# The router's work for five of eight pairs inside the last two steps of the attention loop, with scales and offset applied to logits

### What is the reference?

```python
h = concatenate([tok(x), txt(x_txt)], axis=1)          # 16 x 177 x 192
h = h + attn(layernorm(h))                             # test-time-trained heads
u = layernorm(h)                                       # the residual that the FFN gets
x = layernorm(u) * gamma + beta                        # its own normalisation
logits = x @ router_w                                  # 192 -> 8
topw, topi = top_k(softmax(logits), 2)                 # weights rescaled to sum to 1
y = sum over the two experts e of w_e * (silu(x @ w1[e]) @ w2[e])
return h + u + y
```

### Which lines change?

The constants of the second normalisation no longer act on the rows that the router sees. The router's weights are multiplied by gamma once; the logits are made from the rows of the first normalisation, and then multiplied by the second scale of their row, and the product of beta and the router's weights is added. For the first five pairs (tiles 0 to 14) the statistics, both scales, the first normalisation, the transposes, the logits, the rows for the table, the residual and their stores move into steps 6 and 7 of the attention loop; transposes and logits stand where filler matmuls stood. The second product for the table goes from VectorE to GpSimd. The routing stage keeps the last three pairs, and its two choices take 15 and 9 tiles where they took 18 and 6. In the front stage several semaphores become one, with the same order of work.

```diff
 # attention stage, GpSimd
+                def second_norm(t):
+                    pool.wait_ge(xu_ready, t + 1)
+                    if t == 0:
+                        pool.wait_ge(r2_ready, 1)
...
+                    nc.gpsimd.tensor_tensor(rxs[:, t % 2, :, 0:DM], xu[:, t], r2[:, 3 * t:3 * t + 3].unsqueeze(2).to_broadcast([P, 3, DM]),
+                                            MUL).then_inc(xs_ready, 1)
...
+                for t in range(EARLY):
+                    second_norm(t)
 # attention stage, ScalarE
                     nc.scalar.activation(sqo[:], ps[:, OI:OI + 3, 0:DM], ACT.Square).then_inc(o_squared, 1)
+                    if isinstance(t, int) and t == PAIRS - 1:
+                        take_routed(3)
                     act.wait_ge(varo_ready, t + 1)
...
+                def norm_routed(t):
...
+                    for k in range(3):
+                        last = nc.scalar.activation(xu[:, t, k], h[:, 3 * t + k], ACT.Identity, bias=rshift[:, 3 * t + k:3 * t + k + 1],
+                                                    scale=r1[:, 3 * t + k:3 * t + k + 1])
+                    last.then_inc(xu_ready, 1)
+                def take_routed(t):
...
+                    act.wait_ge(rT_ps, t + 1)
...
+                    nc.scalar.copy(ft_hi[:, t % 2], psb[:, c:c + N3])
+                    nc.scalar.copy(ft_lo[0:LO, t % 2], psb[0:LO, c + 512:c + 512 + N3]).then_inc(ft_ready, 1)
...
+                    if isinstance(t, int) and t == PAIRS - 2:
+                        act.wait_ge(gathered, 2)
+                        nc.scalar.activation(r1[:, known], h_mv[:, known, 1], ACT.Sqrt, bias=eps5[:]).then_inc(std1, 1)
                     outer(t, u)
...
+                    if isinstance(t, int) and t == PAIRS - 2:
+                        act.wait_ge(v2_ready, 1)
+                        nc.scalar.activation(r2[:, known], r2[:, known], ACT.Sqrt, bias=eps5[:]).then_inc(std2, 1)
+                        norm_routed(0)
+                        norm_routed(1)
+                        take_routed(0)
+                        norm_routed(2)
+                        take_routed(1)
+                        norm_routed(3)
+                        take_logits(0)
+                        norm_routed(4)
+                        take_routed(2)
+                        take_logits(1)
                 schedule(act, before, step)
+                take_logits(2)
+                take_routed(4)
+                take_logits(3)
+                take_logits(4)
 # attention stage, VectorE: step(t, u)
                     if more(t, 1):
                         normalised(t + 1)
+                    if isinstance(t, int) and t == PAIRS - 2:
+                        gather_statistics(range(EARLY))
                     new_weights(t, u)
...
                     if more(t, 1):
                         sums(t + 1, 1 - u)
+                    else:
+                        residual(3)
+                        residual(4)
+                        dve.drain()
+                    if isinstance(t, int) and t == PAIRS - 2:
+                        gather_statistics(range(EARLY, EARLY + 1))
+                        first_rates()
+                    if isinstance(t, int) and t == PAIRS - 1:
+                        gather_statistics(range(PAIRS - 2, PAIRS - 1))
                     outer(t, u)
+                    if isinstance(t, int) and t == PAIRS - 2:
+                        second_rates()
...
                     add(t, u)
+                    if isinstance(t, int) and t == PAIRS - 2:
+                        residual(0)
+                        residual(1)
+                        residual(2)
 # attention stage, TensorE: step(t, u)
                         queries(t + 1, 1 - u, x_after=more(t, 2))
                     else:
-                        keep_warm(2)
+                        turn_routed(2)
+                        logits(1)
                     outer(t, u)
                     if more(t, 2):
                         inner(t + 2, u)
+                    elif more(t, 1):
+                        keep_warm(3)
                     else:
-                        keep_warm(3)
+                        turn_routed(3)
+                        logits(2)
                     back(t, u)
                     if more(t, 2):
                         inner_rest(t + 2, u)
+                    elif more(t, 1):
+                        turn_routed(0)
+                        turn_routed(1)
                     else:
-                        keep_warm(1)
+                        turn_routed(4)
                     project(t, u)
+                    if isinstance(t, int) and t == PAIRS - 2:
+                        logits(0)
                 schedule(pe, before, step)
-                keep_warm(2)
+                logits(3)
+                logits(4)
 # routing stage, ScalarE
+                nc.scalar.activation(r1[:, new], h_mv[:, new, 1], ACT.Sqrt, bias=eps5[:]).then_inc(std1, 1)
...
+                normalise(0)
+                normalise(1)
+                nc.scalar.activation(r2[:, new], r2[:, new], ACT.Sqrt, bias=eps5[:]).then_inc(std2, 1)
+                take_x(0)
+                normalise(2)
+                take_x(1)
+                take_x(2)
 # routing stage, VectorE
+                    nc.vector.tensor_tensor(logit[:, c], logit[:, c], of_tiles(r2[:, c]), MUL)
+                    dve.drain()
+                    nc.vector.tensor_tensor(logit[:, c], logit[:, c], bias[:].unsqueeze(1).to_broadcast([P, n, EXP]), ADD)
+                    dve.drain()
                     for k, (x, oh) in enumerate(((logit, oh1), (rest, oh2))):
...
+                choose(slice(0, 3 * EARLY))
+                for n in range(len(LATE)):
+                    take_logits(n)
+                dve.drain()
+                choose(slice(3 * EARLY, TILES))
 # routing stage, TensorE
+                keep_warm(1)
+                pe.wait_ge(padded, 3)
+                nc.tensor.matmul(psb[:, BIAS:BIAS + EXP], beta_hi[:], raw_hi[:], start=True, stop=False)
+                nc.tensor.matmul(psb[:, BIAS:BIAS + EXP], beta_lo[:], raw_lo[:], start=False, stop=True).then_inc(bias_ps, 1)
...
+                transposes(0)
+                keep_warm(1)
+                transposes(1)
+                logits(0)
+                keep_warm(1)
+                transposes(2)
+                logits(1)
+                logits(2)
                 keep_warm(3)
```

More of the change, by code:

```diff
@@ L140, in front_stage @@
                 sem(n) for n in ("x_ready", "xT_ps", "xT_ready", "q_ps", "q_squared", "ss_ready", "nrm_ready", "qe_ready", "sums_mm"))
[L141 to L142 removed]
+            small_ps, small_out = sem("small_ps"), sem("small_out")
             out_ps, out_done = sem("out_ps"), sem("out_done")
@@ L227, in _ @@
                 masked(3, 1)
[L228 to L243, removed]
+                nc.gpsimd.memset(eps6[:], 1e-6).then_inc(basics, 1)
+                pool.wait_ge(basics, 8)
+                nc.gpsimd.memset(gram[:], 0.0).then_inc(basics, 1)
+                pool.wait_ge(basics, 9)
+                nc.gpsimd.memset(new[:], 0.0).then_inc(basics, 1)
+                pool.wait_ge(basics, 10)
+                nc.gpsimd.memset(pick[:, 0], 0.0).then_inc(basics, 1)
+                pool.wait_ge(basics, 11)
+                nc.gpsimd.memset(pick[0:1, 0], -1.0).then_inc(basics, 1)
+                pool.wait_ge(basics, 12)
+                nc.gpsimd.memset(pick[:, 1], 1.0).then_inc(basics, 1)
+                pool.wait_ge(basics, 13)
+                nc.gpsimd.memset(pick[0:1, 1], 0.0).then_inc(basics, 1)
+                pool.wait_ge(basics, 14)
+                nc.gpsimd.memset(wall_lo[LO:LOA, 0:DM], 0.0).then_inc(basics, 1)
+                pool.wait_ge(basics, 15)
                 pool.wait_ge(con_in, 16)
@@ L462, in _ @@
                                                           den[r, 2:3], kept[r], MUL, ADD)
-                last.then_inc(new_ready, 1)
+                last.then_inc(small_out, 1)
                 add_chunks(7)
@@ L677, in attention_stage @@
             keys_ps, z_read = sem("keys_ps"), sem("z_read")
+            EARLY = 5
+            rxs = sb("rxs", [P, 2, 3, ROW])
+            ft_hi, ft_lo = sb("ft_hi", [P, 2, N3]), sb("ft_lo", [P, 2, N3])
+            w_in, gathered, std1, v2_ready, std2, r2_ready, routed = (
+                sem(n) for n in ("w_in", "gathered", "std1", "v2_ready", "std2", "r2_ready", "routed"))
+            xu_ready, xs_ready, res_ready, rT_ps, ft_ready, logit_ps, logit_out = (
+                sem(n) for n in ("xu_ready", "xs_ready", "res_ready", "rT_ps", "ft_ready", "logit_ps", "logit_out"))
+            known = slice(0, 3 * EARLY + 3)
             zcol, tcol = slice(DM, 2 * DM), slice(2 * DM, ALLC)
@@ L705, in _ @@
                 sp.wait_ge(zeroed, 16)
+                for t in range(EARLY):
+                    sp.wait_ge(xs_ready, 2 * t + 2)
```

(123 more changed lines are left out.)

188 lines of the change are left out of this document (91 added, 97 removed).

### What did one profiled run look like?

The page is one execution under the profiler, slowest core; times in us unless marked ns, Lnnn a source line. Parts: engine busy times, 40 slices in busy tenths (PEclk is TensorE's granted clock), DMA queues, the critical chain, the costliest instruction groups (busy, mean ns, idle before and its releaser), DMA issues. The chain is left out here.

```text
span 650.4 us, 11231 instructions
## 1 busy us (share of the span) xinstructions
PE 597.5 (92%) x3548; PEld 500.2 (77%) x3549; DVE 389.1 (60%) x959; ACT 274.5 (42%) x551; POOL 232.2 (36%) x213
## 2 busy tenths in 40 slices
PE   6799899999989999998889677999999999999993
PEld 2455468893767888884558465999999999999993
DVE  4486669662558888887545795455455555544430
ACT  1323432032355555532066054655555555555530
POOL 6520433001000000000010074467777777777753
PEclk9999999997989999999978789999999999999997
DMA  6996000008930000000044001123333233332100
GB/s 152 236 245 176 25 1 1 0 2 266 271 149 1 1 1 1 0 1 0 0 141 142 1 1 31 35 47 51 52 49 49 43 46 49 49 49 42 35 12 1
DMA packets 25629, 39.84 MB, mean 61 GB/s; under 512 B 7002, under 2 KB 21294, under 8 KB 25214
## 3 DMA queue, kind: packets, MB, share of 16 engines
q1 hardware_dynamic: 12750, 26.03, 14.2%
q0 software_dynamic: 12288, 11.88, 10.9%
q10 hardware_dynamic: 560, 1.55, 0.9%
HBM read 28.86 MB, written 10.54 MB: 61 GB/s over the span
## 5 line engine op out<-in xcount | busy, mean ns | idle before, releaser
L1569 POOL DMA_INDIRECT out_h<-exp_ys,exp_into x60 | 107.0, 1783 | 60.3 <-DVE exp_ys L1666 46.5
L1729 PE MATMUL ps<-all_room,exp_hT 128*128 x720 | 121.8, 326 | 0.0
L1729 PEld LDWEIGHTS ps<-all_room,exp_hT 128*128 128x128 f32 x720 | 116.3, 190 | 0.0
L1613 ACT ACTIVATE exp_hT<-ps 128x512 f32<-128x512 f32 x90 | 53.7, 598 | 105.0 <-PE ps L1716 104.9
L1559 POOL DMA_INDIRECT exp_xs<-table,exp_row x60 | 62.3, 1039 | 25.2 <-issue 17.4
L1211 POOL MEMSET route_rt_lo<- 64x8 f32 x1 | 0.1, 99 | 174.1 <-POOLq L1791 174.1
L1716 PE MATMUL ps<-exp_xA_hi,exp_wA_hi 128*128 128x256 f32 x180 | 54.7, 304 | 0.4 <-DVE exp_xB L1655 0.4
L1716 PE MATMUL ps<-exp_xB,exp_wB_lo 128*128 128x256 f32 x180 | 50.9, 283 | 0.0
L1716 PE MATMUL ps<-exp_xB,exp_wB_hi 128*128 128x256 f32 x180 | 50.9, 283 | 0.0
L1716 PE MATMUL ps<-exp_xA_lo,exp_wA_hi 128*128 128x256 f32 x180 | 50.8, 282 | 0.0
L1716 PE MATMUL ps<-exp_xA_hi,exp_wA_lo 128*128 128x256 f32 x180 | 50.7, 282 | 0.0
(11 more groups left out here) (375 smaller groups left out, 1365.6 us busy)
## 6 DMA issues: line engine op xcount, KB each, us to landing
all_room<-in_fw SPq DMA_DIRECT2D x1, 4608.0 KB, 36.5
all_room<-in_win SPq DMA_DIRECT2D x8, 480.0 KB, 30.4
all_room<-in_w SPq DMA_DIRECT2D x5, 720.0 KB, 14.8
all_room<-in_fw SPq DMA_DIRECT2D x1, 3072.0 KB, 13.0
all_room<-in_fw SPq DMA_DIRECT2D x2, 1536.0 KB, 23.0
table<-route_xs SPq DMA_DIRECT2D x8, 289.5 KB, 2.8
out_h<-all_h SPq DMA_DIRECT2D x16, 96.0 KB
front_later<-early_tok ACTq DMA_DIRECT2D x4, 378.0 KB
```

The costliest lines, as they stand in the source:

```text
L1569: pool.indirect_dma_start(out=acc, out_offset=bass.IndirectOffsetOnAxis(ap=into[:, u, k:k + 1], axis=0), in_=ys[:, u, k], in_offset=None, ...
L1613: nc.scalar.activation(hT[:, u, 2 * b:2 * b + 2], psb[:, HC + 512 * b:HC + 512 * b + 512].rearrange("p (c n) -> p c n", c=2), ACT.Silu).th ...
L1729: last = nc.tensor.matmul(psb[:, y:y + DM], hT[:, u, c, P * k:P * k + P], down_w[:, ds(e, 1), c].rearrange("p a d -> p (a d)"), start=(c = ...
```

### What were the times without the change?

| what | value |
| --- | --- |
| median of 3 runs | 650.36 us (648.4 to 652.3) |
| time of the profiled execution | 652.23 us |
| span of its profile | 650.4 us |
| busy, TensorE / VectorE / ScalarE / GpSimd | 597.5 / 389.1 / 274.5 / 232.2 us |
| mean granted TensorE clock | 0.968 |
| TensorE busy from 316 to 334 us | 13.51 of 18 us |
| TensorE busy from 342 to 367 us | 20.08 of 25 us |
| TensorE busy from 404 to 640 us | 236.00 of 236 us |

### What happened to the run time?

The kernel now needs 1.4% less time.

| | before | after |
| --- | --- | --- |
| median | 649.93 us of 4 runs (648.4 to 652.3) | 640.46 us of 4 runs (640.29 to 641.98) |
| ratio | | 0.9863 (95% interval 0.9836 to 0.989) |
| profiled execution, and its span | 652.23, 650.4 us | 640.29, 638.5 us |
| busy, TensorE / VectorE / ScalarE / GpSimd | 597.5 / 389.1 / 274.5 / 232.2 us | 586.8 / 387.4 / 272.3 / 250.1 us |
| mean granted TensorE clock | 0.968 | 0.965 |

What follows compares the result with a forecast made beforehand. The prediction took a chain of small dependent operations, not an engine's busy share, to bound the kernel where the change acts. Its terms, -25 + 3 + 2.5 + 1.5 = -18 us, gave 632 us, between 626 and 639.

Steps and rivals of the forecast that it cites:

- the stage is a chain of small dependent operations: Routing stage, first VectorE operation to ranking release: 39.9 us, all on the path; five pairs done earlier remove about 25 us.
- the first choice takes 5.5 to 6 us and the stage some 15 us: Routing stage: choice of experts for 15 tiles, two more operations each, 5.5 to 6 us; whole stage some 15 us.
- The scales: Routing stage: scales and their roots were counted at about 4 us.
- the choice of nine tiles: Routing stage: the second choice of experts, for nine tiles, was counted at about 5 us.
- The 1.5 us that the prediction put down for GpSimd's products beside VectorE: GpSimd's products running beside VectorE: 1.5 us added to the forecast.
- the three late pairs run beside the choice: Routing stage, ScalarE: nine rows at 0.46 us and six copies, some 8 to 9 us, inside the first choice.
- the attention loop pays about 5.5 us: Attention loop: aggregations and rates with ScalarE round trip about 3 us; longer transposes and logits, two trailing, about 2.5 us.
- the residual additions fit into the idle time of VectorE: Attention loop: five residual additions, about 0.75 us, fit into VectorE's idle 2.61 and 2.92 us.
- The strongest way to a slower kernel: In-order queues stack ten inserted turns at 2.9 us, 29 us, giving about 655 us; chance of slower 0.02.

### Why was the prediction partly right and missed its range?

The main cause of the 1.4% is that the routing stage, from VectorE's first operation to the release of the ranking, shrank from 39.86 to 19.36 us: five of eight pairs no longer go through it one after the other. It is 20.5 us of gain on the path between the two profiled executions (an estimate puts 4.5 of them down to TensorE's half clock in that stage of before), and 8.6 us of it were given back elsewhere: 6.1 in the attention loop, most of it in the last two steps, 1.0 at the start of the expert stage, 1.5 ahead of the attention loop.

- **That the stage is a chain of small dependent operations, and what is taken out of it is gained: right.** The ranking was released 12.9 us earlier and the experts started 12.9 us earlier (402.94 to 390.04); nothing of the shorter stage was lost on the way there.
- **That the first choice takes 5.5 to 6 us and the stage some 15 us: the step that failed.** The choice of 15 tiles took 10.7 us and the stage 19.36. The scales (3.3 us for 4) and the choice of nine tiles (5.3 us for 5) were sized well. In the choice six operations with two SBUF inputs waited for six GpSimd instructions, 0.72 to 1.40 us each instead of 0.28, 4.9 us in all. With memsets in place of these products and additions, which the kernel then leaves out, the same choice took 6.0 us. The 1.5 us that the prediction put down for GpSimd's products beside VectorE were a third of it.
- **That the three late pairs run beside the choice, 8 to 9 us on ScalarE, and inside it: they did, but only just.** The chain was priced on the wrong engine. ScalarE's last copy for them ended 11.3 us into the stage, and on TensorE the bias products, transposes, fillers and two-part logits follow each other without a gap, and the last logits were done 12.6 to 13.0 us into the stage, when the choice was done at 14.1. The choice at its forecast length would have ended at about 9.3, and the late pairs would have set the end: with the reading instructions taken away the stage was 22.82 us with TensorE at half clock and 18.00 us where it was at full for the larger part. The 15 us weren't had in either case; a stage wholly at full clock wasn't measured.
- **That the attention loop pays about 5.5 us, 3 for statistics and 2.5 for transposes and logits: the size fits (6.1 us) by luck, the reason only half.** At full clock the added work costs 2.8 us (1.1 up to the step before last, 26.3 for 24.6 us behind it). The other 3.3 us are TensorE at half clock in the last step: the same instructions took 29.59 us from one product of VectorE in the step before last (`ttt_zh`) to the routing stage with it and 26.29 without, and two more executions without it took 26.30. The prediction had no term for the clock.
- **That the residual additions fit into the idle time of VectorE: right.** They take 2.09 and 1.41 us there, and the wait ahead of the variance in the last step went from 2.92 to 1.19 us.
- **The strongest way to a slower kernel, in-order queues that stack ten waits of 2.9 us: it didn't come.** VectorE's longest wait in these steps is 3.63 us, for the gradients of the last step, and 0.77 at full clock.

The bill of the miss: -18 forecast, -11.9 between the two profiled executions. The stage missed by 4.5 us, of which 1.5 had been put down for GpSimd, so 3.0; attention by 0.6; the start of the expert stage and the front, for which there was no term, by 1.0 and 1.5. The medians differ by 2.4 us less than the profiled executions, as the profiled one of before lay above its median: the forecast took its terms from that execution of 652.23 us and subtracted them from a median of 650.36.

Of the clock: TensorE's two idle stretches ahead of the last step, 1.64 and 1.70 us, don't explain it alone. With them filled the clock fell there too, and in a second execution of the changed kernel it fell only after some 9 us without a gap of over 0.1 us. The Trainium skill, page "TensorE: Matmul & The Clock Gate", section "Part 1: The HAM clock gate", states that the number of slow matmuls at the start of one kernel differs from run to run. These traces show the like late in a kernel: the same instructions ran the last step at half clock in one execution and at full in another. What lets it fall there stays open.

### What carries over to other kernels?

When work is moved off a chain, price every engine's part of what stays behind: here a second chain on TensorE ended only 1.1 to 1.5 us ahead of the one that set the end, and shortening that one alone gained the stage at most 1.4 us. A GpSimd instruction that reads SBUF isn't free beside a row of small two-input VectorE operations: six of them cost 4.9 us beside the choice of experts and 5.1 us beside the ranking. A filler matmul that is put in for the clock is itself work where TensorE is on the path: two of them were 3.5 us of the late chain at half clock.

### What was not expected of the hardware?

- A waiting VectorE operation on 128x120 elements ends 0.11 to 0.14 us after the GpSimd instruction that it waits for, so its length tells the wait: 0.28 became 0.72 to 1.40 us. A scan (0.56 to 1.51 us) and an operation with a scalar on 24 elements a partition (0.18 to 1.04 us) were held in the same way.
- TensorE's clock fell to half while the trace shows it busy: after 309.54 us there is no gap of over 0.1 us in one execution of the changed kernel, and the clock was at half from about 319 to 329 us.
- Executions of one kernel on one core spread with that clock: 638.4 to 645.9 us for the kernel with the idle stretches filled.
